# Attention over a graph in paired heads: queries split over both row halves, the mixing layer two rounds behind

## The diff under test

The pair's query product is split into two products of 128 columns, one in each half of the rows, written to the two banks that the projection uses (in columns that the projection leaves free); for this the Gram matrices and the slope bias are kept in both row halves. The mixing slot moves to the second place of a round and works on the graph two rounds back. Bias, exponential and normalisation are numbered one step earlier and the output product one later. The order of the stages within a step changes on all four engines. The transfers of `zt_now` and `z_now` have a semaphore and a wait each, and the store follows both loads. Left out below: the set-up of the duplicated Gram matrix and slope bias, and their tiles' shapes.

```diff
@@ -8,10 +8,11 @@
 EPS = 1e-5
 
 MIX = "mix"
-SLOTS = [0, 1, 2, 3, MIX]
-LAG = dict(y=0, y_sb=0, read=0, fold=0, values=1, scores=1, weighted=1, masked=1, least=1, bias=2, exp=3,
-           reciprocal=3, normalised=3, transposed=4, back=5, applied=5, attended=5, projected=6, relu=6, out=6,
-           mix_bias=5, mix_leaky=6, residual=6)
+SLOTS = [0, MIX, 1, 2, 3]
+MIX_BEHIND = 2
+LAG = dict(y=0, y_sb=0, read=0, fold=0, values=1, scores=1, weighted=1, masked=1, least=1, bias=1, exp=2,
+           normalised=2, reciprocal=3, transposed=4, back=5, applied=5, attended=5, mix_bias=5, projected=6, relu=6,
+           mix_leaky=6, out=7, residual=7)
 
 
...
@@ -172,12 +174,12 @@
                 r = i * 2 + par
                 self.kind, self.at, self.i, self.r, self.par = SLOTS[at], at, i, r, par
                 self.is_mix = self.kind == MIX
-                self.g = r - 1 if self.is_mix else r
-                self.n = r * NS + at
-                if type(r) is int and r == 0 and at < MIX_AT:
-                    self.n = at + 1
-                if type(r) is int and r == B:
-                    self.n = r * NS
+                self.g = r - MIX_BEHIND if self.is_mix else r
+                self.n = r * NS + at + 1 - MIX_BEHIND
+                if type(r) is int and r < MIX_BEHIND:
+                    self.n = r * HP + at + (1 if at < MIX_AT else 0)
+                if type(r) is int and r >= B:
+                    self.n = B * NS + 1 - MIX_BEHIND + r - B
                 self.exists = type(self.g) is not int or 0 <= self.g < B
                 self.mixes = self.g + 1
...
@@ -263,14 +265,22 @@
             sp.wait_ge(s_zt, 2 * CHUNKS)
             sp.wait_ge(s_z, T * CHUNKS)
 
+            def last_of(g):
+                return (g + 1) * HP if type(g) is int and g < MIX_BEHIND else g * NS + NS - MIX_BEHIND
+
+            def load_t(pair, par, first):
+                g = pair * 2 + par
+                if not first:
+                    sp.wait_ge(a_sc, last_of(g - 2))
+                rows = slice(par * K, (par + 1) * K)
+                for r in range(2):
+                    sp.dma_start(zt_now[r * K:(r + 1) * K, par, :],
+                                 zt[rows, bass.ds(pair, 1), :].rearrange("p b n -> p (b n)")).then_inc(d_zt[par], 16)
+
             def load(pair, par, first):
                 g = pair * 2 + par
                 if not first:
-                    sp.wait_ge(a_av, (g - 2) * NS + (HP if type(g) is int and g == 2 else HP - 1))
-                rows = slice(par * K, (par + 1) * K)
-                for r in range(2):
-                    sp.dma_start(zt_now[r * K:(r + 1) * K, par, :],
-                                 zt[rows, bass.ds(pair, 1), :].rearrange("p b n -> p (b n)")).then_inc(d_z[par], 16)
+                    sp.wait_ge(a_av, last_of(g - 2))
                 sp.dma_start(z_now[:, par, :, :],
                              z[:, :, bass.ds(g, 1), :].rearrange("p t b k -> p t (b k)")).then_inc(d_z[par], 16)
 
@@ -279,13 +289,16 @@
                 sp.dma_start(ov[:, bass.ds(g, 1), :], xd[:, bass.ds(g, 1), :]).then_inc(s_out, 16)
 
             for par in range(2):
+                load_t(0, par, True)
                 load(0, par, True)
             for par in range(2):
+                load_t(1, par, False)
                 load(1, par, False)
             with nc.Fori(2, B // 2, engines=[mybir.EngineType.SP]) as i:
                 for par in range(2):
+                    load_t(i, par, False)
+                    load(i, par, False)
                     store(i * 2 + (par - 4))
-                    load(i, par, False)
             for g in range(B - 4, B):
                 store(g)
             sp.wait_ge(s_out, 16 * B)
@@ -372,9 +385,9 @@
 
             def attend(i, par):
                 for p in range(NS):
+                    residual(i, par, p)
                     bias(i, par, p)
                     normalise(i, par, p)
-                    residual(i, par, p)
 
             rounds(mybir.EngineType.Pool, attend)
 
...
@@ -450,13 +463,14 @@
                 before = two_before(s)
                 if before is not None:
                     act.wait_ge(a_sc, before.n)
-                act.activation(y[:, s.two, :], bank[AY][:, N:2 * N], ACT.Copy).then_inc(a_ys, 1)
+                act.activation(y[:, s.two, :].rearrange("p (h n) -> p h n", h=2), psum[:, CT:CT + 2, N:N + P], ACT.Copy)\
+                    .then_inc(a_ys, 1)
 
...
@@ -506,12 +520,12 @@
 
             def attend(i, par):
                 for p in range(NS):
+                    y_to_sbuf(i, par, p)
                     back(i, par, p)
-                    y_to_sbuf(i, par, p)
+                    values(i, par, p)
                     relu(i, par, p)
+                    read(i, par, p)
                     exponentials(i, par, p)
-                    read(i, par, p)
-                    values(i, par, p)
 
             rounds(mybir.EngineType.Activation, attend)
 
@@ -679,13 +693,13 @@
 
             def attend(i, par):
                 for p in range(NS):
+                    reciprocal(i, par, p)
                     weigh(i, par, p)
+                    whole(i, par, p)
+                    mix_leaky(i, par, p)
+                    mask(i, par, p)
                     attended(i, par, p)
                     mix_bias(i, par, p)
-                    mix_leaky(i, par, p)
-                    reciprocal(i, par, p)
-                    whole(i, par, p)
-                    mask(i, par, p)
                     least(i, par, p)
 
             rounds(mybir.EngineType.DVE, attend)
...
             pe.wait_ge(s_negadj, 1)
 
+            def pair_up_to(s, at):
+                b = slot_at(s.i, s.par, at)
+                while b.is_mix or not b.exists:
+                    at -= 1
+                    if type(b.r) is int and b.r < 0:
+                        return None
+                    b = slot_at(s.i, s.par, at)
+                return b
+
+            def wait_attended(b):
+                if b.exists:
+                    pe.wait_ge(m_bias if b.is_mix else p_at, b.mixes if b.is_mix else b.pairs)
+
             def weights_y(i, par, p):
                 s = pair_at(i, par, p, "y")
                 if s is None:
                     return
                 if s.kind == 0:
-                    pe.wait_ge(d_z[s.gp], (s.i + 1) * 48)
+                    pe.wait_ge(d_zt[s.gp], (s.i + 1) * 32)
                 if s.after(1):
                     pe.wait_ge(a_ys, s.pairs - 1)
-                before = slot_at(s.i, s.par, s.at - LAG["applied"] - 1)
-                if before.exists:
-                    pe.wait_ge(m_bias if before.is_mix else p_at, before.mixes if before.is_mix else before.pairs)
-                two = gram[:, 2 * s.kind:2 * s.kind + 2, :].rearrange("k h m -> k (h m)")
-                pe.matmul(bank[AY][:, N:2 * N], two, zt_now[0:K, s.gp, :], start=True, stop=True).then_inc(a_y, 1)
+                projected = pair_up_to(s, s.at - LAG["projected"] - 1)
+                if projected is not None:
+                    pe.wait_ge(p_cat, projected.pairs)
+                for h in range(2):
+                    rows = slice(h * K, (h + 1) * K)
+                    two = gram[rows, 2 * s.kind:2 * s.kind + 2, :].rearrange("k h m -> k (h m)")
+                    last = pe.matmul(bank[CT + h][:, N:N + P], two, zt_now[rows, s.gp, h * P:(h + 1) * P],
+                                     start=True, stop=True)
+                last.then_inc(a_y, 1)
+
+            def mix_values(i, par, p):
+                s = mix_at(i, par, p, "scores")
+                if s is None:
+                    return
+                pe.wait_ge(m_ht_sb, s.mixes)
+                pe.wait_ge(a_u, s.n - 1)
+                apart(pe)
+                for t in range(T):
+                    last = pe.transpose(bank[SC + 1][:, t * K:(t + 1) * K], m_ht[:, t * P:(t + 1) * P],
+                                        ident[0:K, 0:K])
+                last.then_inc(m_tr, 1)
 
             def scores(i, par, p):
                 s = at_stage(i, par, p, "scores")
@@ -835,13 +880,9 @@
                         last = pe.matmul(bank[SC][:, t * N:(t + 1) * N], m_ht[:, t * P:(t + 1) * P], m_ht[:, :],
                                          start=True, stop=True)
                     last.then_inc(a_sc, 1)
-                    for t in range(T):
-                        last = pe.transpose(bank[SC + 1][:, t * K:(t + 1) * K], m_ht[:, t * P:(t + 1) * P],
-                                            ident[0:K, 0:K])
-                    last.then_inc(m_tr, 1)
                     return
                 before = slot_at(s.i, s.par, s.at - 1)
-                if before.exists and before.is_mix:
+                if before.is_mix and before.exists:
                     pe.wait_ge(m_hv_sb, before.mixes)
                 for t in range(T):
                     for h in range(2):
@@ -870,12 +911,7 @@
                 if s is None:
                     return
```

(37 more changed lines are left out.)

## The program it belongs to

```python
h = relu(layernorm(x))
x = x + graph_convolution(h, adj)             # products with adj, then one small dense layer
z = relu(layernorm(x))
# 8 heads, each for every graph:
h_k = z @ Wh[k]                               # 64 -> 128
s   = (h_k @ h_k.T) * adj                     # 256 x 256; where s == 0: -1e16
cat = concat_k(softmax(s) @ h_k + bh[k])      # 1024 features
c   = leaky_relu(cat, 0.01)
# one more layer of the same form over all heads (the mixing layer):
m   = c @ W_out                               # 1024 -> 64
a   = softmax(where((m @ m.T) * adj == 0, -1e16, (m @ m.T) * adj))
x   = x + leaky_relu(a @ m + b_out, 0.01)
```

## Baseline

| | before |
|---|---|
| time, median of 3 (lowest to highest) | 834.03 us (832.53 to 834.04) |
| profiled execution, its own time | 834.22 us |
| its span | 832.4 us |
| TensorE busy (matmul) | 753.2 us, 90% |
| VectorE busy | 656.1 us, 79% |
| ScalarE busy | 606.8 us, 73% |
| GpSimd busy | 484.7 us, 58% |
| mean granted TensorE clock | 0.971 |

### Profiler output for the unedited kernel

How to read it: one execution, slowest core, us unless ns; L and a number is a source line. 1 busy time by engine, 2 the same in 40 slices (tenths; PEclk the granted TensorE clock), 3 DMA queues, 4 the chain that set the end, 5 groups by cost and what they waited for, 6 DMA issues and landing times.

```text
span 832.4 us, 19215 instructions
## 1 busy us (share of the span) xinstructions
PE 753.2 (90%) x6077; PEld 534.1 (64%) x6077; DVE 656.1 (79%) x933; ACT 606.8 (73%) x1800; POOL 484.7 (58%) x796
## 2 busy tenths in 40 slices
PE   1998479999999999999999999999999999999984
PEld 1666346766666666666666666766666666666663
DVE  5484366888888888888888888888888888888872
ACT  1222146888888888888888888888888888888882
POOL 5565223566666665666566666666666666666661
PEclk9999659999999999999999999999999999999997
DMA  6000000000000000000000000000000000000000
GB/s 162 1 0 1 17 4 11 11 14 13 9 10 13 13 13 13 13 13 13 13 10 12 13 13 13 13 13 13 13 13 9 8 11 13 13 13 13 13 4 7
DMA packets 25829, 12.05 MB, mean 14 GB/s; under 512 B 12360, under 2 KB 25680, under 8 KB 25808
## 3 DMA queue, kind: packets, MB, share of 16 engines
q1 hardware_dynamic: 22736, 10.76, 5.2%
q10 hardware_dynamic: 3072, 1.02, 0.6%
HBM read 3.38 MB, written 2.10 MB: 7 GB/s over the span
## 4 chain that ended last, share of the span: by engine, by line
PE 49%; DVE 16%; issue 13%; ACT 13%; POOL 8%; DMA 1%; POOLq 0%; ACTq 0%; DVEq 0%; SPq 0%
PE psum L864 13%; PE psum L892 8%; PE psum L849 7%; ACT u L478 7%; PE psum L821 7%; POOL u L361 6%; DVE u L619 5%; DVE u L629 5%; PE psum L921 3%; ACT cat L503 3%; PE psum L905 3%; PE psum L727 2%; PE psum L720 2%; PE psum L916 2%; ACT y L453 1%
## 5 line engine op out<-in xcount | busy, mean ns | idle before, releaser
L361 POOL TENSOR_SCALAR u<-u,rs 128x256 f32<-128x256 f32 x576 | 389.8, 693 | 245.9 <-DVE rs L653 245.9
L478 ACT ACTIVATE u<-u,shift 128x256 f32<-128x256 f32 x576 | 285.9, 511 | 3.4 <-POOL shift L349 3.4
L491 ACT ACTIVATE pt<-psum 128x1024 f32<-128x1024 f32 (+1 forms) x160 | 150.3, 939 | 123.2 <-PE psum L864 120.9
L619 DVE TENSOR_TENSOR u<-psum,neg_adj 128x1024 f32<-128x1024 f32 (+1 forms) x160 | 178.0, 1112 | 68.2 <-PE psum L849 66.8
L864 PE MATMUL psum<-ident,u 128*128 128x128 f32 x1152 | 161.3, 281 | 33.5 <-POOL u L361 33.5
L864 PEld LDWEIGHTS psum<-ident,u 128*128 128x128 f32 x1152 | 124.8, 142 | 98.0 <-issue 98.0
L640 DVE TENSOR_REDUCE least_u<-u 128x4 f32<-128x1024 f32 (+1 forms) x160 | 178.1, 1113 | 5.5
L849 PE MATMUL psum<-zt_now,y 64*128 64x256 f32 x1024 | 175.7, 394 | 2.9 <-DVE u L619 2.9
L629 DVE SCALAR_TENSOR_TENSOR u<-u 128x1024 f32<-128x1024 f32 (+1 forms) x160 | 174.7, 1092 | 0.1
L892 PE MATMUL psum<-pt,z_now 128*64 128x256 f32 x1024 | 139.6, 394 | 2.0 <-ACT pt L491 1.4
L849 PEld LDWEIGHTS psum<-zt_now,y 64*128 64x128 f32 x1024 | 122.2, 191 | 13.8 <-ACT y L453 2.7
(11 more groups left out here) (74 smaller groups left out, 587.3 us busy)
## 6 DMA issues: line engine op xcount, KB each, us to landing
zt_now<-zt SPq DMA_DIRECT2D x64, 64.0 KB, 2.0
xs<-in_x_dram SPq DMA_DIRECT2D x4, 512.0 KB, 11.3
z_now<-z SPq DMA_DIRECT2D x32, 64.0 KB, 2.0
out_dram<-xs SPq DMA_DIRECT2D x32, 64.0 KB, 1.5
head_w<-in_L_gnn_Wh_dram ACTq DMA_DIRECT2D x2, 256.0 KB
adj_raw<-in_adj_dram SPq DMA_DIRECT2D x1, 256.0 KB, 4.8
out_w<-in_L_gnn_W_out_dram ACTq DMA_DIRECT2D x1, 256.0 KB
l_raw<-in_L_gnn_weight_dram ACTq DMA_DIRECT2D x2, 80.0 KB, 4.8
```

The costliest lines, as they stand in the source:

```text
L361: last = pool.tensor_scalar(here, here, rs[:, s.buf, h * T + t:h * T + t + 1], 1.0, ALU.mult, ALU.mult)
L478: last = act.activation(here, here, ACT.Exp, bias=shift[:, s.buf, row], scale=-MASKED, accum_out=total[:, s.buf, row])
L491: act.activation(pt[:, s.two, 0:m, :, :].rearrange("p h t n -> p (h t n)"), psum[:, PT:PT + m, :].rearrange("p h n -> p (h n)"), ACT.Copy) ...
L619: dve.tensor_tensor(u[:, s.buf, 0:m, :, :].rearrange("p h t n -> p h (t n)"), psum[:, SC:SC + m, :], adj2, ALU.mult).then_inc(a_u, 1)
```

## Timing with the edit

Run time went down by 4.6%.

| | before | after |
|---|---|---|
| time, median | 833.97 us (4 runs, 832.53 to 834.04) | 795.04 us (4 runs, 794.40 to 795.17) |
| ratio, 95% interval | | 0.9536 (0.9519 to 0.9552) |
| span of the profiled execution | 832.4 us | 793.4 us |
| TensorE busy | 753.2 us | 727.8 us |

A forecast was written before the change was run, and what follows sets the result against it. TensorE's own queue was taken to bound the rounds; savings of 0.85 and 0.3 us bring a round from 21.87 to about 20.7 us, 36 us over some 32 rounds; 834 - 36 + 3 gives about 802 us, range 786 to 822.

The forecast's parts named there:

- Its mechanism: In the middle rounds TensorE's own queue sets the step time: busy 21.01 us of a 21.87 us round, idle 0.86.
- its sum as written: Whole run: 834 us, less 36 over some 32 rounds, plus 3 at the end, given as about 802 us.
- The halves save 0.85 us of TensorE's work in a round: Query product in four pair steps: halving its roughly 0.4 us saves about 0.2 us each, 0.85 us of a round.
- The waits at the mixing layer give back 0.3 us: TensorE's idle time at the mixing layer: earlier reciprocal and mixing a round later give back 0.3 us a round.
- the early reciprocal: Reciprocal first in VectorE's step: shortens transposes' wait for GpSimd's normalisation; with the later mixing layer, 0.3 us a round.
- The end costs 3 us: End of the run: the last mixing layer's serial chain of about 12 us comes two steps later, costing 3 us more.
- The 36 us that it gave the rounds: Middle of the run: rounds fall from 21.87 to about 20.7 us, 36 us over some 32 rounds.
- The transfers cost nothing: Transfers: they wait earlier than they are needed, at no cost.
- The way to slower: ScalarE's and VectorE's new orders add 0.3 us waiting per step beyond the saving: round 0.6 us longer, about 856 us; slower 0.12.

## Review

### Why the prediction was right

The prediction was 802 us with a range of 786 to 822 us; measured were 795.04 us. Its mechanism held in the main: TensorE's own queue set the step, and less of it made the round shorter, in three of the four steps of a round that hold a query product. The sizes of its terms were off in both directions, and its sum as written, 834 less 36 plus 3, is 801 and not 802.

- **The main cause.** The 39 us have two parts of about the same size, and each gave its time without the other. The query product split over both row halves, put alone into the kernel before, gave 811.7 us against 833.9 (ratio 0.9721), though in a form that leaves out what would keep it apart from a running sum; the rest of the change, called the new order here, with the product left whole, gave 813.6 us (ratio 0.9757). The sum of the two is 42.5 us, nearly the 39 that both gave together.
- **The halves save 0.85 us of TensorE's work in a round.** That term was right as work: TensorE's busy time in a round fell from 21.01 to 20.16 us with the halves alone. Where the product stands by itself, the next one starts 0.32 us behind it instead of 0.54. The Trainium skill, TensorEngine Tiling (Array Packing), section Overview, gives up to a factor of two where the contracted size is at most 64; 0.54 against 0.32 us agrees. As time of a round the term was sized too high: the round fell by 0.60 us in the old order and by 0.61 us in the new one. In the new order three steps became 0.20 us shorter and the fourth not at all (4.63 us with the whole product, 4.62 with the halves): ScalarE is busy for 4.6 us of it and VectorE for 4.5 to 4.6. The prediction multiplied a saving of TensorE by all four steps without asking each step who ends last in it.
- **The waits at the mixing layer give back 0.3 us.** Sized too low: the new order alone took 0.55 us off a round of 21.87 us. TensorE's idle time in it fell from 0.86 to 0.21 us while its busy time rose by 0.10 us.
- **One reason given for it, the early reciprocal, was wrong.** The prediction took the reciprocal at the front of VectorE's step as one cause of shorter waits. With the reciprocal put back behind the weighting and the mixing layer's sums the changed kernel took 793.4 us, no longer than without. Normalisation still ended 1.0 us before the transposes. What the trace after shows is more time between the two: 2.4 us at the mixing layer, where before the transposes waited 0.61 us.
- **The end costs 3 us.** Wrong in sign: from the last pair's scores to the last output the kernel before took 33.0 us and the changed one 32.0 us; the chain behind the last mixing layer's scores is 10.14 us in both. The errors partly cancelled: from the halves the sum had 27 us (0.85 times 32) where 18.6 to 22.2 were measured, from the rest 7 us (10 less 3) where it was 20. The 36 us that it gave the rounds came out at 36.5, from the first pair's scores to the last's; that the sum fits so well is luck.
- **The transfers cost nothing.** Right: between 140 and 780 us no wait of an engine is put down to a transfer, and the first query product started at 101.99 us where it had been 103.11.
- **The way to slower, new waits on ScalarE and VectorE, did not come about, and it was near.** Orders that differ in one or two places from one of the two kernels were mostly slower than both. With the output product a step earlier the changed kernel took 864.4 us: the next graph's first output product then waited 1.35 us once a round for the sum in its bank to be read. With the scores alone moved ahead of the projection the kernel before took 848.6 us, with the exponential alone a step earlier 895.2 us, with both 893.9 us.

What stays open: which parts of the new order are enough for its 20 us. The early reciprocal is not among them. The output product's later step is needed with this mixing slot; the earlier scores and the earlier exponential did harm by themselves. Reading the mixing layer's sum ahead of the exponential, which would take away the wait that made the earlier exponential so dear, was not tried by itself.

### What to carry to other kernels

A product whose contracted size is 64 leaves half of the rows free: with its operands in both row halves and its results in two banks, splitting its columns over the halves brought such a product from 0.54 to 0.32 us here, where it stands by itself. Count such a saving step by step, though: in the step that ScalarE's 4.6 us of work filled, nothing of it was left. In a pipeline of in-order queues the order on four engines is one design: judge a reordering as a whole, since its parts, tried one by one, can each look like a loss (here 2 to 7.5%) while the whole gains 2.4%.

### What the hardware showed that I had not expected

A short idle time of TensorE can cost more than itself. With the mixing slot first in the round and the output product a step earlier TensorE stood idle for 1.52 us in one step; the granted clock of that step was 0.80, between its levels of 2.4 and 1.2 GHz, and the eight transposes in it took 1.97 us where they take 1.09 us at full clock:

```profile
522.69 1.30 PE L930 MATMUL psum<-pt,z_now 128*64 128x256 f32 x8 [1.52 <-ACT pt L505]
523.93 1.97 PE L905 MATMUL psum<-ident,u 128*128 128x128 f32 x8
```

In the kernel before and in the changed one the rounds ran at 1.00, with idle times up to 0.61 us. But a longer wait does not always have this price. With only the output product a step earlier TensorE waited 1.35 us once a round, and the clock stayed at 1.00. With only the exponential a step earlier it waited 1.2 us once in every round, and one round in four ran at 0.87. The windows of a round of the first, and of two rounds of the second that follow each other:

```profile
470.50:493.40 22.90, 20.51 (x191) 14.32 (x188) 19.08 (x28) 18.32 (x55) 10.16 (x24) 1.00 0.05 11
```

```profile
477.92:501.31 23.39, 21.40 (x179) 14.94 (x179) 18.57 (x28) 18.40 (x56) 12.18 (x24) 1.00 0.05 11
501.31:526.79 25.48, 24.29 (x179) 16.96 (x179) 18.66 (x28) 18.78 (x56) 12.18 (x24) 0.87 0.04 10
```

So a reordering that opens a longer wait in a round may pay a second time, in the products behind it; which waits do, these runs do not show.
